# A gated cross-attention block with a mixture of experts: score runs of 512 keys, another order of the small stages

### Which function is being tuned?

```python
def attention(v, k, q):                       # k = v = ctx_1024 (16, 1601, 128), q = layernorm(x) (16, 256, 128)
    qh, kh, vh = split(q @ wq.T + bq), split(k @ wk.T + bk), split(v @ wv.T + bv)      # 16 heads of 8
    attn = softmax(einsum('bhqd,bhkd->bhqk', qh, kh) / sqrt(8), axis=-1)
    return merge(einsum('bhqk,bhkd->bhqd', attn, vh)) @ wd.T + bd
def ffn(x):
    scores = sigmoid(x @ gate_W) * route_scale
    w, idx = top_k(scores, 2);  gate = onehot(idx) weighted by w / w.sum()
    y = gelu(x @ W1[e] + b1[e]) @ W2[e] + b2[e]                                        # 8 experts, 64 hidden units
    return sum_e(gate[e] * y[e]) + gelu(x @ Ws1 + bs1) @ Ws2 + bs2
x = x + tanh(g_xattn) * attention(ctx_1024, ctx_1024, layernorm(x))
x = x + tanh(g_ffn) * ffn(layernorm(x))
```

### What does the change do?

The maxima are taken over three runs of 512 keys and one of 4 x 65 remaining keys of four pairs of heads: 26 reductions a step in place of 32. On GpSimd and in the sync engine's queue the maxima's split and move stand ahead of the split of the keys and the split and store of the queries. The first keys are split on VectorE, run by run; the beginning holds only the first keys and the first chunk of queries. The sums of the softmax are brought as 128 x 32, inverted, written to device memory and spread from there. The five hidden units of the feed-forward part stand side by side, behind an activation that is there for its table; the experts' biases are rows of the shared unit's second weight, and each output unit is issued in two halves with a P between them. Normalising and the dense bias move from VectorE to GpSimd. PLAN is a new one.

```diff
-RUN = 401
-RUN0 = [400 * i for i in range(4)]
+RUN, RUNS = 512, CTX // 512
+REST = CTX - RUN * RUNS
...
-S_AHEAD = 12
+FULL = GP * QTILES * RUNS
+SUNITS = FULL + QTILES
+S_AHEAD = 10
...
-FIRST, LAST = Q_FIRST, FFN_FIRST + 4 * (CHUNKS - 1) + 3
+FIRST, LAST = -2, 4 * CHUNKS + 5
...
 PLAN = (
-    "SPSVSPSaSPVSPbPSSaSPVPSSPVPSbPVPSVSPSaSPVPSbPSSPVPSaSPSVSaPVSPbPSSPVPSbSPSVPSSPVS",
-    "PSVPSaSPSPVPSVPSaSPSPVSPSVSPaSSPVSPSaSPSPSVPSSPVSaaPSPSVaSPPSVPSPSVPSSPVPSSPVS",
-    "PSPVSaPVSPSaSPVSPSaSPVPSSaPVPSSPSPVPSSaSPaaVSSPVPSaSPVPbPSaSSPVaSPSPSVPSaSSVSPPSSVP",
-    "SPSVSPSaPVPSSPPVPSSaPVaSSPVPSaSPSaSPVSPSVaSPSPSPSVPSSPaSVPSSPVPSSVPSPSSPVPSSPV",
+    "PSkSPVPSvPSVPSSPVPSSPVPkSSPVPSkSPVPSSPVPSSPVPSSPVTPSPVPdPSSPVPVPSkSPVPS",
+    "yPcSPVSSPvSPVPSSPVPSSPVPSvSPSVPVSPyPcSPVPSVvPSSfSPVPSTyPcSPVSPSVPyPcSPVSPSVPSfS",
+    "PSPVPSkSPVPVPkSPSkPVPSSPVPSfSPVPSSPVPSSPVPSSPVPSSPVTPSSPVPSkSPVSPSfffffSSPVS",
+    "vSPVPSvSPSvPVPSSPVPSqSPVPSSPVPSSPVPSSPVPVPdPSSvSPVTPSqPSVPSSPVPSSPVPSSPV",
 )
...
+PROLOGUE = [("A", ("K", 0, i)) for i in range(4)] + [("A", ("QT", 0, 0)), ("A", ("QP", 0, 0))]
...
 # sync engine
+            load(vctx, ctx_t[0]).then_inc(vctx_in, 16)
+            store_keys(0)
+            load_context("K", kctx, 1, kctx_in)
+            store_queries(0)
+            load_operands(0)
             for s in range(FIRST, LAST + 1):
                 b = s // 2
+                if 0 <= s - 1 < STEPS:
+                    move_outputs(s - 1)
+                if s % 2 == 1 and b + 2 < BATCH:
+                    store_keys(b + 2)
                 if 0 <= s + 3 < STEPS:
                     load_operands(s + 3)
-                if 0 <= s - 1 < STEPS:
-                    move_outputs(s - 1)
...
-                if s % 2 == 0 and 0 <= b + 2 < BATCH:
-                    store_keys(b + 2)
-                if chunk_of(s, Q_FIRST) is not None:
-                    store_queries(chunk_of(s, Q_FIRST))
...
+                if s % 2 == 0 and 0 <= b - 1 < BATCH:
+                    spread_sums(b - 1)
...
                 if 0 <= s + 1 < STEPS:
                     move_maxima(s + 1)
+                if s % 4 == 3 and 0 < (s + 5) // 4 < CHUNKS:
+                    store_queries((s + 5) // 4)
...
+            def spread_sums(b):
+                sp.wait_ge(den_done, b + 1)
+                if b > 0:
+                    sp.wait_ge(r_in, 32 * b)
+                sp.dma_start(r_dram.rearrange("m s q -> (m s q)").rearrange("(p q) -> p q", q=32),
+                             den[:, :]).then_inc(r_written, 16)
+                sp.wait_ge(r_written, 16 * (b + 1))
+                if b > 0:
+                    sp.wait_ge(attn_done, b)
+                for side in range(2):
+                    sp.dma_start(den_all[64 * side:64 * side + 64, :],
+                                 r_dram[:, side].unsqueeze(1).broadcast_to([2 * GP, DH, SEQ])).then_inc(r_in, 16)
...
 # GpSimd, in the loop over the steps
                 if s % 2 == 0 and 0 <= b - 1 < BATCH:
...
+                    divide(b - 1)
                 if 0 <= s + 1 < STEPS:
+                    split_maxima(s + 1)
+                if s % 2 == 0 and b + 2 < BATCH:
+                    split_keys(b + 2)
+                if s % 4 == 3 and 0 < (s + 5) // 4 < CHUNKS:
+                    split_queries((s + 5) // 4)
...
 # ScalarE
+                if kind == "FH" and i == 0:
+                    act.activation(spare[:, :], one[0:1, :], ACT.Gelu)
...
 # TensorE
+            def ffn_output(c, i, half):
+                tok = slice(128 * i, 128 * i + 128)
+                if half == 0:
                     if i == 0:
+                        pe.wait_ge(gated, c + 1)
+                    y = b_slot(("FY", c, i))[:, 0, 0:128]
+                    for m in range(3):
                         pe.matmul(y, hid[:, m, tok], w2_s[:, m, :], start=(m == 0), stop=False)
-                pe.matmul(y, hid_s[:, tok], ws2_s[:, :], start=False, stop=False)
-                last = pe.matmul(y, g_t[:, tok], b2s_s[:, :], start=False, stop=True)
                 else:
+                    y = b_ps[B_SLOT["FY", c, i]][:, 0, 0:128]
+                    pe.matmul(y, hid[:, 3, tok], w2_s[:, 3, :], start=False, stop=False)
+                    pe.matmul(y, hid_s[:, tok], ws2_s[:, :], start=False, stop=True).then_inc(b_filled, 1)
...
             def row_scores(n):
...
+                if i < FULL:
+                    p, t, c = i // (QTILES * RUNS), i // RUNS % QTILES, i % RUNS
+                    parts = [(p, 0, RUN * c, RUN)]
+                else:
+                    t = i - FULL
+                    parts = [(p, REST * p, RUN * RUNS, REST) for p in range(GP)]
+                for p, to, k0, n_keys in parts:
+                    for side in range(2):
+                        rows = slice(SIDE * side, SIDE * side + ROWS)
+                        last = pe.matmul(slot[:, side, to:to + n_keys], q_op[buf][rows, p, 128 * t:128 * t + 128],
+                                         k_op[buf][rows, p, k0:k0 + n_keys], start=True, stop=True)
...
 # VectorE
+            def split_run(i):
+                dve.wait_ge(a_taken, a_done("K", 0, i))
+                k0, n_keys = KRUN[i]
+                whole, parts = k_t[:, k0:k0 + n_keys], [k_parts[:, part, k0:k0 + n_keys] for part in range(3)]
+                dve.tensor_copy(parts[0], whole).then_inc(k_first, 1)
+                dve.wait_ge(k_first, 4 * i + 1)
+                dve.tensor_tensor(whole, whole, parts[0], ALU.subtract).then_inc(k_first, 1)
...
```

More of the change, by code:

```diff
@@ L137, with sequence @@
[L137 to L145, removed]
+    "PSkSPVSPSvPSVPSSPVPSSPVPkSSPVPSkSPVPSSPVPSSPVPSSPVTSPSVPdPSSPVPVPSkSPVPS",
+    "yPcSPVSSPvSPVPSSPVPSSPVPSvSPSVPVSPyPcSPVPSVvPSSfSPVPSTyPcSPVSPSVPyPcSPVSPSVPSfS",
+    "PSPVPSkSPVPVPkSPSkPVPSSPVPSfSPVPSSPVPSSPVPSSPVPSSPVTPSSPVPSkSPVSPSfffffSSPVS",
+    "vSPVPSvSPSvPVPSSPVPSqSPVPSSPVPSSPVPSSPVPVPdPSSvSPVTSPSqPSVPSSPVPSSPVPSSPV",
+)
+def sequence(letter, phase):
+    before = {"v": [phase - 1] if phase % 2 else [], "k": [phase - 1] if phase % 2 else [],
+              "f": list(range(1, phase)), "y": [0] if phase == 1 else [], "c": [0] if phase == 1 else []}
+    return sum(PLAN[p].count(letter) for p in before.get(letter, []))
@@ new lines, in order @@
+def order(s):
+    phase, b, events = s % 4, s // 2, []
+    count = {letter: sequence(letter, phase) for letter in "kvqfyc"}
+    scores = iter(range(SCORE_PAIRS * s, SCORE_PAIRS * (s + 1)))
+    values = iter(range(KTILES * s - 1, KTILES * (s + 1) - 1))
+    maxima = iter(range(SUNITS * (s + 1) + S_AHEAD, SUNITS * (s + 2) + S_AHEAD))
+    for letter in PLAN[phase]:
+        n = count.get(letter, 0)
+        if letter in count:
+            count[letter] += 1
+        if letter == "P":
+            n = next(scores)
+            if 0 <= s < STEPS:
+                events.append(("P", n))
+        elif letter == "V":
+            n = next(values)
+            if 0 <= n < KTILES * STEPS:
+                events.append(("V", n))
+        elif letter == "S":
+            n = next(maxima)
+            if 0 <= n < SUNITS * STEPS:
+                events.append(("S", n))
+        elif letter == "T":
+            if 0 <= s + 1 < STEPS:
+                events.append(("A", ("T", s + 1, 0)))
+        elif letter == "k":
+            if 0 < b + 2 < BATCH:
+                events.append(("A", ("K", b + 2, n)))
+        elif letter == "v":
+            if 0 <= b + 1 < BATCH:
+                events.append(("A", ("V", b + 1, n)))
+        elif letter == "q":
+            c = (s + 5) // 4
+            if 0 < c < CHUNKS:
+                events.append(("A", (("QT", "QP")[n], c, 0)))
+        elif letter == "f":
+            c = (s - 4 - phase) // 4
+            if 0 <= c < CHUNKS:
+                events.append(("A", ("FH", c, n - 3) if n >= 3 else (("FT", "FL", "FG")[n], c, 0)))
+        elif letter in "yc":
+            c = (s - 8 - phase) // 4
+            if 0 <= c < CHUNKS:
+                events.append(({"y": "Y", "c": "Z"}[letter], ("FY", c, n)))
+        elif 0 <= b - 1 < BATCH:
+            events.append(("B", ("D", b - 1, 0)))
+    return events
@@ new lines, with step_of, ring_a, slots_b @@
+PROLOGUE = [("A", ("K", 0, i)) for i in range(4)] + [("A", ("QT", 0, 0)), ("A", ("QP", 0, 0))]
+ORDER = {s: order(s) for s in range(FIRST, LAST + 1)}
+def step_of(unit):
+    return next(s for s in ORDER if any(u == unit for _, u in ORDER[s]))
+def ring_a():
+    at, n = {}, 0
+    for kind, unit in PROLOGUE + [event for s in ORDER for event in ORDER[s]]:
+        if kind in "AP":
+            at[unit] = n
+            n += 2 if kind == "P" else 1
+    return at
+def slots_b():
+    slot, free, own, last, held, n = {}, {}, {}, [0] * BB, None, 0
+    for kind, unit in [event for s in ORDER for event in ORDER[s]]:
+        unit = ("S", unit, 0) if kind == "S" else unit
+        if kind in "SBY":
+            slot[unit] = min((i for i in range(BB) if i != held), key=lambda i: last[i])
+            free[unit] = last[slot[unit]]
```

(149 more changed lines are left out.)

390 lines of the change are left out of this document (155 added, 235 removed), and 4 rows, old and new, of the table A_UNITS.

### Where does the old version spend its time?

One profiled execution on the slowest core, in us unless ns is written; L12 is line 12 of the kernel. 1 busy time (PEld: TensorE's weight loads), 2 busy tenths in 40 slices (PEclk: granted clock), 3 DMA queues, 4 the chain that ended last, 5 costly groups with the idle time before them and its releaser, 6 DMA issues.

```text
span 1657.9 us, 26852 instructions
## 1 busy us (share of the span) xinstructions
PE 1296.2 (78%) x10019; PEld 461.3 (28%) x10019; DVE 1102.3 (66%) x1459; ACT 1111.1 (67%) x1996; POOL 381.7 (23%) x270
## 2 busy tenths in 40 slices
PE   1377686858897888969899688968899688898765
PEld 0022222222232223323233223323233222332123
DVE  5386586858686677848677586848677585888011
ACT  1016585848885697747977488748977588778741
POOL 6313031130413032030323023130322113000101
PEclk9558898979799798979899797989989797999685
DMA  4962435453643345453443545443543545301001
GB/s 139 192 134 54 99 66 105 103 106 70 134 87 77 84 91 105 84 128 59 117 87 64 109 111 105 85 108 71 124 84 66 111 91 105 66 17 37 11 17 32
DMA packets 66899, 146.42 MB, mean 88 GB/s; under 512 B 9225, under 2 KB 33490, under 8 KB 66770
## 3 DMA queue, kind: packets, MB, share of 16 engines
q1 hardware_dynamic: 66770, 144.72, 41.2%
HBM read 88.04 MB, written 56.65 MB: 87 GB/s over the span
## 4 chain that ended last, share of the span: by engine, by line
PE 53%; ACT 11%; DVE 8%; POOL 7%; issue 7%; DMA 7%; SPq 6%; POOLq 0%; ACTq 0%; DVEq 0%
PE o_ps L633 20%; PE a_ps L618 14%; ACT probs L454 9%; PE b_ps L602 7%; DVE run_max L772 6%; SPq L328 5%; PE a_ps L563 4%; DMA m_dram<-nm_parts 2%; PE a_ps L559 2%; POOL k_t L394 2%; DMA o_dram<-o_s 2%; POOL k_parts L398 2%; POOL k_parts L392 2%; POOL k_parts L396 2%; PE b_ps L583 1%
## 5 line engine op out<-in xcount | busy, mean ns | idle before, releaser
L772 DVE TENSOR_REDUCE run_max<-b_ps 128x2 f32<-128x802 f32 x1024 | 969.6, 988 | 380.9 <-PE b_ps L602 370.0
L454 ACT ACTIVATE probs<-a_ps 128x512 f32<-128x512 f32 (+1 forms) x1664 | 901.0, 594 | 317.5 <-PE a_ps L618 313.2
L618 PE MATMUL a_ps<-q_op,k_op 51*128 51x256 bf16 (+1 forms) x3328 | 346.3, 288 | 246.3 <-ACT probs L454 131.4
L633 PE MATMUL o_ps<-probs,v_op 128*32 128x512 f32 (+1 forms) x3328 | 475.8, 646 | 0.7 <-issue 0.3
L602 PE MATMUL b_ps<-k_op,q_op 48*128 48x401 bf16 x2048 | 348.5, 359 | 51.8 <-DVE run_max L772 27.4
L618 PEld LDWEIGHTS a_ps<-q_op,k_op 51*128 51x128 bf16 (+1 forms) x3328 | 120.1, 98 | 595.1 <-ACT probs L454 415.7
L602 PEld LDWEIGHTS b_ps<-k_op,q_op 48*128 48x128 bf16 x2048 | 100.9, 97 | 312.9 <-DVE run_max L772 237.3
L422 POOL TENSOR_TENSOR attn<-num,den 128x256 f32<-128x256 f32 x16 | 11.6, 727 | 448.8 <-DVE den L808 448.8
L633 PEld LDWEIGHTS o_ps<-probs,v_op 128*32 128x32 f32 (+1 forms) x3328 | 67.2, 111 | 109.9 <-issue 73.1
L392 POOL TENSOR_TENSOR nm_parts<-nm_t,one 8x256 bf16<-8x256 f32 x32 | 19.3, 603 | 333.5 <-ACT nm_t L484 333.5
L756 DVE SCALAR_TENSOR_TENSOR y_s<-b_ps,tgf,x_s 128x128 f32<-128x128 f32 x32 | 11.2, 351 | 116.4 <-PE b_ps L585 116.4
(11 more groups left out here) (92 smaller groups left out, 694.4 us busy)
## 6 DMA issues: line engine op xcount, KB each, us to landing
k_op<-k_dram SPq DMA_DIRECT2D x64, 600.4 KB, 9.4
k_dram<-k_parts SPq DMA_DIRECT2D x32, 600.4 KB, 7.0
kctx<-ctx_t SPq DMA_DIRECT2D x16, 800.5 KB, 4.6
vctx<-ctx_t SPq DMA_DIRECT2D x16, 800.5 KB, 4.6
k_dram<-k_parts SPq DMA_DIRECT2D x32, 400.2 KB, 7.1
o_dram<-o_s SPq DMA_DIRECT2D x32, 256.0 KB, 7.7
g_all<-g_dram SPq DMA_DIRECT2D x16, 512.0 KB, 5.8
k_dram<-k_parts SPq DMA_DIRECT2D x32, 200.1 KB, 6.7
```

The source lines that it names most:

```text
L454: act.activation(probs[0:keys, unit % PB, :], a_ps[at % AB][0:keys, :], ACT.Exp, scale=SCALE).then_inc(a_taken, 1)
L618: last = pe.matmul(a_ps[(at + side) % AB][0:KEYS[t], SEQ * a:SEQ * a + SEQ], k_op[buf][rows, slot, 128 * t:128 * t + KEYS[t]], q_op[buf][r ...
L633: pe.matmul(o_ps[32 * j:32 * j + 32, :], v_op[s // 2 % 2][0:KEYS[t], t, GP * (s % 2) + j, :], probs[0:KEYS[t], unit % PB, :], start=(t == ...
L772: dve.tensor_reduce(run_max[:, t, :, p, c:c + 1].rearrange("q v o -> q (v o)"), b_ps[at % BB][:, :, 0:RUN], AX.X, ALU.max).then_inc(b_take ...
```

### How fast was the old version?

| what | value |
|---|---|
| median of 3 runs (lowest, highest) | 1653.06 us (1650.62, 1654.22) |
| the profiled execution: time, span | 1659.64 us, 1657.9 us |
| TensorE matmul busy | 1296.2 us, 78% |
| VectorE, ScalarE, GpSimd busy | 1102.3 us (66%), 1111.1 us (67%), 381.7 us (23%) |
| one maximum, 128 x 802 from PSUM, x1024 | 988 ns |
| one reciprocal of the sums, 128 x 256, x16 | 1747 ns |
| granted TensorE clock, mean of the span | 0.873 |

### What happened to the run time?

Change in run time: -12.0%.

The kernel takes 1453.71 us (median of 4 runs, 1451.72 to 1461.53) against 1653.64 us in the same comparison: a ratio of 0.880, with a 95% interval of 0.8764 to 0.8836. It is 200 us faster, where 139 us were forecast, and lies 1.3 us under the low end of the range. One execution in the experiments, with one S between score pairs, ran in a slower state (1485.72 us) and is left out of that kernel's median.

What follows compares the result with a forecast made beforehand. TensorE, taking everything in program order, was held to set the pace between first and last scores, so its waits are lost time. Sum: 1653 - 90 - 20 - 12 - 25 + 8 = 1514 us, range 1455 to 1570.

Steps and rivals of the forecast that it cites:

- Take off about 90 us, since the queries stand ahead of the maxima: Steps: TensorE's wait for shifted maxima, 96.6 us in 7 waits, put down to query split and stores; about 90 us off.
- Of 40 us less of table loads, 20 reach TensorE: Waits for exponentials, 105.5 us: with Gelu in one block per chunk, ScalarE loads tables some 40 us less, 20 counted.
- Folding the bias: 12 us: TensorE's bias product, 17.0 us, is folded into the shared product; 12 us off.
- the columns are the same: Maxima runs of 512 leave TensorE's columns as they were; VectorE's 6 of 32 starts saved a step count as nothing.
- 25 us in the beginning: Before the first scores: keys split on VectorE, next chunk's queries no longer ahead; first maxima some 25 us before 117.7 us.
- 8 us lost in the end: After the last copy: reciprocals' extra trip through memory, about 4 us, and two output units before the gates, about 4 us.

### Why the direction was right, and which step of the sum failed

**The main cause.** In the kernel before, the negated maxima reached TensorE behind the keys: once in four steps it stood some 14 us because four GpSimd passes over the keys (12 us) and six key stores (9 us) went first; in the other step with keys the Gelu units lasted about as long and hid the same delay. As long as that stood, fewer table loads were worth nothing: with only the Gelu units put together, and 42 table loads gone, the kernel before took 1652.72 us, and TensorE's waits for the maxima grew from 114 to 143 us. With only the keys put behind the maxima it took 1616.99 us, with both 1565.37 us (1655 us unchanged). So 90 of the 200 us are the shorter path of the maxima together with the fewer table loads that it lets count. In the kernel after, spreading the Gelu units again costs 63.6 us, putting the queries ahead again 42 us, a single row score between most score pairs 13 us; these prices hold beside the rest of the new kernel and need not add up. The reverse, the keys put ahead of the maxima again in the kernel after, was not tried. What is left of the difference between 1565 and 1454 us was not taken apart further; the beginning gave 11.6 us of it or of the parts above, the end 3.9 us.

**Take off about 90 us, since the queries stand ahead of the maxima.** This step failed in its reason. I had read twelve query stores ahead of a move in the beginning and put the wait of each fourth step down to them. The chain of that step in the kernel before has no query in it: keys from 897.95 us on GpSimd, key stores from 910.17 us, the maxima at 919.52 us. With the queries alone moved, the kernel before became slower, 1708.05 us, and its wait for the maxima stayed at 113.0 us. That the term paid at all is luck: the same change also puts the maxima ahead of the keys, which I had not counted. The queries come second: with only the keys put behind the maxima, the query stores stood ahead of the maxima in the six longest of the waits left (53.5 of 71.2 us), and putting the queries ahead again in the kernel after cost 42 us. The wait of 114.1 us fell to 59.3, so the term itself was 54.8 us, not 90: the maxima's move now stands in every second step behind 1.6 MB of context, and takes 10.5 us. With those loads set apart, the kernel after took 1386.07 us and that wait fell to 11.1 us.

**Of 40 us less of table loads, 20 reach TensorE.** Mis-sized, and the largest miss: TensorE's waits for the exponentials fell by 85.1 us (131.4 to 46.3). 42 loads of 1.28 us went, 53.9 us. What they alone make of these waits is near the 20: 34 us in the kernel before (131.4 to 97.4), 22.6 us in the kernel after (68.9 with the Gelu units spread, 46.3 without); but in time spreading them costs the kernel after 63.6 us, as matmul time grows by 26 us too. The larger part of the waits is a term that the sum did not have, the spacing: in the new plan two row scores or one value product stand between most score pairs, where the old one often had a single row score, and with one of most such pairs of row scores moved away the waits for exponentials rose by 44.5 us, though the time rose by 12.6 us only. Runs of 512, 26 units a step in place of 32, are part of that plan; what they alone are worth was not tried. The Trainium skill ("ScalarE: Activation LUTs", "What ACT_TABLE_LOAD costs") puts a load at about 1283 ns, which is this trace's mean to the nanosecond, and a switch with its drain at about 2.66 us, where the runs here show 0, 1.2 and 1.5 us of the kernel's time for a load less or more, by what stands beside it.

**Folding the bias: 12 us; the columns are the same.** TensorE's busy time between the first pair and the last copy fell by 40 us. The folding was sized well: in this stretch the bias product took 11.6 us, and the shared product beside it fell from 11.7 to 9.3 us. What failed is that all other matmul time was taken as fixed. Some 26 us more went from work of the same kind, the row scores above all (326.0 to 296.0 us, matmuls that overlap others counted in full). The clock of the stretch rose from 0.90 to 0.93, and waits of 14 us, behind which score pairs took 0.61 and not 0.37 us, are gone; how much of the 26 us is the clock and how much the longer runs was not taken apart. I had priced a wait by its length alone. With the context loads set apart, and no unit changed, the clock rose to 0.97: 48 us of waits brought 68 us of time.

**25 us in the beginning, 8 us lost in the end.** The beginning gave 11.6 us: the keys were split 22 us earlier, but the first maxima's move then took 12.68 us behind other loads. The end gained 3.9 us. The parts that were forecast cost about what was forecast (5.3 us from the sums to the quotient, 1.8 us before; 3.4 us of output units between norm and gates). But a whole output unit of 3.2 us, which had stood behind the dense layer, went from the path, the way from the copy to the quotient is longer by 2.6 us only (11.8 against 9.2), and the last four output units, shorter and in part at the faster clock, gave 6.3 us back (13.8 us from the first to the last matmul before, 7.6 us after).

**Right** were the direction and that TensorE, stopped in program order by late maxima, sets the pace. Against the sum of 139 us, the traces' 206 us have 65 us more from the exponentials, 28 us more from matmul time, 12 us more from the end and 10 us from shorter waits for VectorE, 35 us less from the moved maxima and 13 us less from the beginning. Misses on both sides took each other off in part, so that the sum lies this near to the result is luck as well.

### What carries over to other kernels?

Follow the chain behind the longest wait in the very step in which it stands before you name what makes it: a similar queue elsewhere in the trace led here to the wrong part, whose move alone cost 54 us. Follow it again once the first cause is gone: the next queue may then be the one that holds. Where a late operand closes a period, a gain inside the period only lengthens that wait, and shows its worth once the wait is gone; try changes together before you drop one. Keep small transfers that an engine waits for ahead of large ones, in the engine that issues them and in the queue.

### What did the runs show that I had not expected?

- A move of 12 KB took 2.3 us alone, 4.3 us behind twelve query stores and one load of 0.8 MB, and 10.5 us right behind two.
- Waits cost more than their length: with 48.2 us of waits gone, the kernel was 68 us faster, as 35 us of matmul time went with them (clock 0.93 to 0.97). And the other way: with 71 us more of short waits for exponentials and maxima (1.4 and 2.1 us at most), 18.9 us less of the longer ones, the clock rose from 0.90 to 0.92 and the time by 12.6 us only.
- 42 table loads are worth 63.6 us, 51.6 us or nothing, by what else the same steps wait for.
